# A mixture-of-experts stage with nine of its 65 token tiles computed by all experts

## The chip, the cores and the metric

One core of a Trainium2 chip runs the whole program. Its engines are TensorE (PE; PEld is its weight load), VectorE (DVE), ScalarE (ACT), GpSimd (POOL) and SyncE (SP), which here only issues transfers. Each engine works through its own instructions in order; they meet at semaphores. Matrix products land in PSUM, eight banks of 512 32-bit columns by 128 partitions; everything else on the chip is in SBUF; the expert regions and the results lie in the chip's outer memory. The metric is the device time of one execution in microseconds. All data here are 32-bit floats unless a row says bf16.

## What is computed

A small vision transformer on 128 images: patch tokens (64 a picture and a class token, 65 x 128 = 8320 tokens of 128 features), attention, a two-layer network with routing, attention again, and last the mixture, which the change is about:

```python
def _L1_ffn_ref(x, gate_w, gate_b, w1, b1, w2, b2):
    B, S, H, E, K = (8, 1024, 128, 8, 2)
    logits = jnp.einsum('bsh,he->bse', x, gate_w) + gate_b
    topk_vals, topk_idx = jax.lax.top_k(logits, K)
    topk_weights = jax.nn.softmax(topk_vals, axis=-1)
    mask = jax.nn.one_hot(topk_idx, E, dtype=topk_weights.dtype)
    weights = jnp.einsum('bske,bsk->bse', mask, topk_weights)
    h = jax.nn.relu(jnp.einsum('bsh,ehf->bsef', x, w1) + b1)
    expert_out = jnp.einsum('bsef,efh->bseh', h, w2) + b2
    return jnp.einsum('bseh,bse->bsh', expert_out, weights)
# ... earlier layers left out; then:
h = h + _L1_ffn_ref(_layernorm(h, axis=-1), gate_w, gate_b, w1, b1, w2, b2)
```

Each token goes through two of eight experts (128 to 256 features, relu, 256 to 128), weighted by a softmax over its two highest logits.

## The kernel before

The stage is `sparse_mixture`. It doesn't run all experts on all tokens: it sorts the tokens by expert in memory, once for the first choices (k = 0) and once for the second (k = 1), and then runs blocks of 256 sorted rows, each through one expert. The 8320 tokens are 65 tiles of 128, worked through in five groups of T = 13.

*Scatter part.* TensorE's program for group g is written out in this order: the logits of group g + 1 (`logits`, L1478, two rows of the trace per tile), turning that group's x into rows (`turn_x`, L1487, in four parts), the ranks of its tokens within their experts (`ranks`, L1494 and L1496), and then, for group g, the turned weights (`turn_weights`, L1507) and the base of the result (`bases`: h turned, L1516, plus weights times b2, L1520), again in four parts. The parts of `turn_x`, `turn_weights` and `bases` each take turns on two PSUM banks. ScalarE copies each out (L1596, L1605, L1613) and takes the one exponential (L1589). VectorE picks the experts (`choose`, L1681 to L1718) and the row numbers (`seat`, L1725 to L1734). GpSimd then sends the rows of each tile with one indirect transfer per choice (L1463): 65 x 2 = 130. The row buffers are used in turn by even and odd groups, so `copy_x` and `choose` of group g wait until the scatters of group g - 2 have landed (`sent`).

*Table.* Behind the last group VectorE works out which block belongs to which expert (L1741 to L1779); SP writes padding rows (L1411) as soon as the counts are there, and waits for the table and for all scatters.

*Block part.* There are NB = (8320 + 8 x 255) // 256 = 40 blocks per choice, 80 in all, with a ring of R = 4. Per block SP loads 256 rows (L1425); TensorE turns them (L1545), multiplies by w1 (`up`, L1555) and by w2 (`down`, L1564); ScalarE fetches the expert's weights (L1635) and does half of the relus, VectorE the other half, and VectorE weights the results (L1800). GpSimd sends the results to their tokens' rows with two indirect transfers a block (L1470), first choices to one array, second choices to another. Behind the load of the eighth block of k = 1, SP waits until all first-choice results have landed and fetches them in 13 pieces (L1431). In the end it fetches the second ones (L1436), VectorE adds both to the base (L1818, L1823), and the output is stored (L1439).

The piece of SP's block loop that the change rewrites reads, before:

```python
if k == 1 and isinstance(a.index, int) and a.index == 2 * R - 1:
    for i in range(R):
        sp.wait_ge(added[i], 32 * NB // R)
    for c in range(PIECES):
        sp.dma_start(over_tiles(xn, c), in_memory(acc[0], c)).then_inc(piece_in[c], 16)
```

## Time and profile before

| | us |
|---|---|
| median of 3 runs (2006.01 to 2008.24) | 2008.07 |
| the profiled execution | 2000.11 |
| its span, first to last instruction | 1998.1 |
| its mean granted TensorE clock, share of full speed | 0.921 |
| mixture stage, from its first instruction to the end | 1568.6 to 1998.1 |
| row scatters (L1463), first to last start | 1582.2 to 1746.0 |
| result scatters (L1470), first to last start | 1760.4 to 1970.4 |

The profile is one execution, so its times are set against 2000.11, and that execution lies 8 us under the median. Times in the rows are microseconds from the span's start. A 32-bit matmul stands as two instructions in the trace, so "x8" is four products. TensorE's clock has two levels here, 1.2 and 2.4 GHz; a granted clock of 0.50 is the lower, 1.00 the higher, and a value between is a stretch with some of each. In the answers on lines and on time, what stands in brackets at the end of a row is how long the engine was idle before it and what ended that.

### The profile page before, as it was taken

The page shows a single profiled execution, that of the slowest core. Times are in us where ns is not written, and L with a number is a line of the kernel's source. Part 1 is how long each engine was busy: PE and PEld are TensorE (multiplying, and loading weights), DVE is VectorE, ACT ScalarE, POOL GpSimd, SP SyncE. Part 2 cuts the span into 40 slices and gives each one's busy share as a digit, 9 for nine tenths or more (in the row PEclk, how much of TensorE's full clock was granted, in tenths as well). Part 3 has the DMA queues.
Part 4 walks back from the last instruction along what each step waited for, and adds up shares of the span by engine and source line. Part 5 has one row for each costly group of instructions (what it writes and reads, how often), then busy time and mean ns, then how long its engine had stood idle before and what let it go on. Part 6 is the DMA issues. An engine that isn't in the chain of part 4 may idle for free. (4 is left out here: it accounts for less than half of the span.)

```text
span 1998.1 us, 60392 instructions
## 1 busy us (share of the span) xinstructions
PE 1752.0 (88%) x24144; PEld 1275.8 (64%) x24144; DVE 1021.2 (51%) x2949; ACT 834.6 (42%) x2096; POOL 880.8 (44%) x1033
## 2 busy tenths in 40 slices
PE   8999987989999999879998899999997878388781
PEld 3444445667677676638774688888885667377671
DVE  0000036777777777746665455555553523055465
ACT  0000045656555555454445555555554312044340
POOL 0000004777777777700110233333332377757673
PEclk9999998999999999987999999999998755589796
DMA  9877700000000000030000000000000212233535
GB/s 379 329 311 291 287 1 2 4 3 3 3 3 3 3 3 3 4 94 1 1 1 1 2 3 3 2 2 2 2 2 2 60 53 74 74 104 107 170 110 195
DMA packets 68647, 134.75 MB, mean 67 GB/s; under 512 B 12693, under 2 KB 44445, under 8 KB 68413
## 3 DMA queue, kind: packets, MB, share of 16 engines
q1 hardware_dynamic: 57454, 110.68, 15.6%
q0 software_dynamic: 9280, 19.16, 2.9%
q8 instruction: 191, 3.13, 0.6%
q10 hardware_dynamic: 1678, 1.43, 0.2%
q14 instruction: 44, 0.35, 0.1%
HBM read 103.58 MB, written 27.66 MB: 66 GB/s over the span
## 5 line engine op out<-in xcount | busy, mean ns | idle before, releaser
L833 PE MATMUL ps<-xn,s_a_wqkv 128*128 128x260 f32 x1024 | 288.5, 405 | 13.2 <-ACT qk_a L579 8.3
L171 PE MATMUL ps<-x_chunk,s_w_tok 128*128 128x512 f32 x576 | 251.9, 598 | 6.5 <-DMA x_chunk<-in_x_main 6.5
L833 PEld LDWEIGHTS ps<-xn,s_a_wqkv 128*128 128x128 f32 x1024 | 175.7, 192 | 56.8 <-ACT qk_a L579 20.2
L171 PEld LDWEIGHTS ps<-x_chunk,s_w_tok 128*128 128x128 f32 x576 | 109.7, 192 | 147.4 <-issue 147.4
L1470 POOL DMA_INDIRECT out_rows<-pad_rows_m,block_goal_m x160 | 154.8, 967 | 69.8 <-issue 42.1
L551 POOL TENSOR_TENSOR prob_a<-e_a,inv_sum_a 128x512 f32<-128x512 f32 x64 | 66.7, 1042 | 246.9 <-DVE inv_sum_a L775 179.8
L652 ACT ACTIVATE e_a<-e_a 128x585 f32<-128x585 f32 (+1 forms) x128 | 85.2, 665 | 182.2 <-DVE e_a L744 93.7
L481 POOL MEMSET cls_queries_a<- 128x1040 f32 x2 | 1.9, 965 | 346.1 <-POOLq L222 346.1
L1463 POOL DMA_INDIRECT expert_rows<-rows_m,slot_i_m x130 | 125.4, 965 | 47.5 <-issue 39.3
L591 ACT ACTIVATE resT_a<-ps 128x260 f32<-128x260 f32 x256 | 84.7, 384 | 143.5 <-PE ps L850 120.5
L915 PE MATMUL ps<-s_a_wqkv,xn_pair_a 128*64 128x256 f32 x1024 | 138.4, 390 | 2.4 <-issue 1.0
L198 DVE SCALAR_TENSOR_TENSOR h<-ps,s_b_tok,s_pos 128x512 f32 (+1 forms) x16 | 11.3, 747 | 249.2 <-PE ps L179 249.2
L732 DVE TENSOR_REDUCE neg_max_a<-ps 128x8 f32<-128x520 f32 x128 | 89.5, 699 | 93.7 <-PE ps L811 93.7
L535 POOL TENSOR_TENSOR kept_a<-e_a,keep_a 128x585 f32<-128x585 f32 x64 | 87.2, 1363 | 75.4 <-issue 63.2
L873 PE MATMUL ps<-horner_a,probT_a 64*64 64x64 f32 x2048 | 108.9, 219 | 6.4 <-issue 6.4
L1846 ACT ACT_TABLE_LOAD x1 | 1.3, 1283 | 268.3 <-PEq L104 268.3
L883 PE MATMUL ps<-probT_a,horner_a 64*64 64x65 f32 x2048 | 109.0, 223 | 1.6 <-DVE horner_a L691 1.5
L873 PE MATMUL ps<-dv_a,probT_a 64*64 64x64 f32 x2048 | 105.7, 218 | 3.9 <-ACT dv_a L628 3.1
L1555 PE MATMUL ps<-pad_rows_m,rows_m 128*128 128x256 f32 x320 | 90.5, 408 | 18.6 <-issue 16.0
L1261 POOL TENSOR_TENSOR h<-h,mlp_gated 128x320 f32<-128x320 f32 x26 | 22.4, 862 | 186.5 <-DVE mlp_gated L1241 186.5
L579 ACT ACTIVATE qk_a<-ps 128x260 f32<-128x260 f32 x256 | 92.1, 388 | 28.2 <-PE ps L833 25.0
L883 PE MATMUL ps<-probT_a,cls_values_a 64*64 64x1 f32 x2048 | 91.5, 186 | 6.4 <-issue 6.4
(241 smaller groups left out, 4361.2 us busy)
## 6 DMA issues: line engine op xcount, KB each, us to landing
x_chunk<-in_x_main SPq DMA_DIRECT2D x96, 768.0 KB, 8.4
rows_m<-expert_rows SPq DMA_DIRECT2D x80, 130.0 KB
xn<-out_rows SPq DMA_DIRECT2D x13, 320.0 KB, 7.7
h<-out_rows SPq DMA_DIRECT2D x13, 320.0 KB, 6.9
out<-base_m SPq DMA_DIRECT2D x13, 320.0 KB, 8.8
out_rows<-pad_rows_m,block_goal_m POOLq DMA_INDIRECT x160
expert_rows<-pad_rows_m SPq DMA_DIRECT2D x4, 520.0 KB, 8.0
expert_rows<-rows_m,slot_i_m POOLq DMA_INDIRECT x130, 2.3
```

The source lines that it names most:

```text
L171: last = nc.tensor.matmul(ps[:, bank, :], w_tok[:, k, :], xb[:, s, k, :], start=(k == 0), stop=False)
L535: nc.gpsimd.tensor_tensor(columns(kept, t.even), columns(e_of(t), t.even), columns(keep, t.even), ALU.mult).then_inc(kept_done, 1)
L579: nc.scalar.activation(qk[:, t.j // 2, c, :], ps[:, QK_BANK[i], 0:QUAD], ACT.Identity if bias is not None else ACT.Copy, bias=bias[:, i:i ...
L652: nc.scalar.activation(columns(e_of(t), t.even), columns(e_of(t), t.even), ACT.Exp, scale=-SCALE)\
L732: last = nc.vector.tensor_reduce(neg_max[:, :, 0:CH], score(), AX.X, ALU.min)
L833: nc.tensor.matmul(ps[:, QK_BANK[i], 0:QUAD], w_qkv[:, c * P:(c + 1) * P], xn[:, t.h * QUAD:(t.h + 1) * QUAD], start=True, stop=True).then ...
L873: last = nc.tensor.matmul(ps[rows, 2 + n, col:col + DH], pt[rows, k, c, i, 1:SEQ], values[rows, i, c, :], start=True, stop=True)
L883: last = nc.tensor.matmul(ps[other, R_BANK[i], c * SEQ:c * SEQ + cols], values[rows, (t.j - 6) % 2, i, c, :], pt[rows, k, c, i, 0:cols], s ...
L915: last = nc.tensor.matmul(ps[b * DH:(b + 1) * DH, V_BANK, i * CH * DH:(i + 1) * CH * DH] .rearrange("p (c d) -> p c d", c=CH), xs[:, k, i ...
L1463: nc.gpsimd.indirect_dma_start(regions[k][:, :], bass.IndirectOffsetOnAxis(ap=slot_i[:, g % 2, t, k:k + 1], axis=0), rows[:, g % 2, t, 2 * ...
L1470: nc.gpsimd.indirect_dma_start(acc[g // NB][:, :], bass.IndirectOffsetOnAxis(ap=goal[:, g % R, half:half + 1], axis=0), ys[:, g % R, half, ...
L1555: nc.tensor.matmul(ps[:, 1 + 2 * (slot % 2) + f, 0:BLOCK_ROWS], wb[:, slot, f * P:(f + 1) * P], xt[:, slot % 2, :], start=True, stop=True) ...
```

## The change

The tokens are split. 56 tiles are sorted as before, now in four groups of T = 14. The other nine tiles ("dense") are computed in place by all eight experts, each result weighted by the token's weight for that expert, which is zero for six of them: three units of three tiles, 384 columns.

- Per unit: ScalarE copies x into a contiguous tile (`dense_x`); per expert TensorE makes two products of 384 columns (`dense_up`, banks 3 and 5) and six of 128 (`dense_down`, bank 7), ScalarE does two relus of 384 columns (`dense_relu`), and VectorE adds the result times its weight to the base, tile by tile (`dense_sum`). `dense_up` waits for the relu that last read its bank, `dense_down` for the relus and for the sum before.
- Logits, choice and weights of the nine dense tiles are worked out behind the first group (`dense_logits`, `choose_dense`); their bases are a fifth part of three tiles in groups 1 to 3.
- On TensorE unit g - 1 stands at the end of group g's work, and the ranks of group g + 1 now stand behind group g's bases instead of ahead of them. On VectorE sums 0 and 1 stand behind `seat` of groups 2 and 3, ahead of the counts and the table, and sum 2 stands behind the table.
- `turn_x`, `turn_weights` and `bases` have one PSUM bank each instead of two.
- GpSimd sends in the last group all 14 tiles' first choices and then their second ones; `sent` is counted by choice, and the loads of k = 0 wait for the first choices alone. The row scatters are 112.
- There are 35 blocks per choice. Block rows, weights and the dense buffers lie in the SBUF room of weights of earlier stages, no longer over the row buffers.
- Ahead of the first block, TensorE and SP wait for the last dense sum, and SP then stores the nine dense tiles' output. The first results come back in 8 pieces of 7 tiles, one behind the load of every second block from the ninth block of k = 1 on; the second results and the output move in 8 pieces too.

```diff
-    T = 13
-    G = tokens // (T * P)
-    assert G * T * P == tokens
-    SUBS = ((0, 4), (4, 7), (7, 10), (10, T))
+    T, G = 14, 4
+    TILES = tokens // P
+    UT = 3
+    U = (TILES - G * T) // UT
+    assert G * T + U * UT == TILES and U == G - 1
+    sorted_tokens = G * T * P
+    SUBS = ((0, 4), (4, 8), (8, 11), (11, T))
     S = len(SUBS)
-    TILES = G * T
-    PIECES = 13
-    PT = TILES // PIECES
+    PIECES = 8
+    PT = G * T // PIECES
+    DT = TILES - G * T
+    turn = {}
+    for g in range(G):
+        for s in range(S + (g > 0)):
+            turn[g, s] = len(turn)
+    N = UT * P
     K = 2
-    LB = -(-tokens // BLOCK_ROWS)
-    NB = (tokens + E1 * (BLOCK_ROWS - 1)) // BLOCK_ROWS
+    LB = -(-sorted_tokens // BLOCK_ROWS)
+    NB = (sorted_tokens + E1 * (BLOCK_ROWS - 1)) // BLOCK_ROWS
     R = 4
...
+        blk = [tile[:, 0:2 * ROW].rearrange("p (i c) -> p i c", c=ROW) for tile in block_room]
+        wb = [tile[:, i * WB:(i + 1) * WB] for tile in weight_room for i in range(2)]
+        xs = dense_room[0][:, 0:N]
+        d_hid = [tile[:, 0:N] for tile in dense_room[1:]]
...
-            for i in range(2):
-                sp.wait_ge(sent[i], 16 * K * T * len(range(i, G, 2)))
             sp.wait_ge(pads_in, 16 * (2 * K + K * E1))
             for k in range(K):
+                for i in range(2):
+                    sp.wait_ge(sent[i][k], 16 * T * len(range(i, G, 2)))
+                if k == 0:
+                    sp.wait_ge(d_summed, U * E1)
+                    sp.dma_start(out[0:tokens, :].rearrange("(p t) d -> p t d", t=TILES)[:, G * T:TILES, :],
+                                 base[:, G * T:TILES, :]).then_inc(stored, 16)
+
                 def step(j, at, k=k):
...
+                        sp.dma_start(blk[g % R][:, :, :], regions[k][bass.ds(row, BLOCK_ROWS), :]
+                                     .rearrange("(h p) c -> p h c", p=P)).then_inc(loaded[g % R], 16)
+                        c = (a.index - 2 * R) // 2
+                        if k == 1 and c >= 0 and a.index % 2 == 0 and c < PIECES:
+                            if c == 0:
+                                for i in range(R):
+                                    sp.wait_ge(added[i], 32 * len(range(i, NB, R)))
+                            sp.dma_start(over_tiles(xn, c), in_memory(acc[0], c)).then_inc(piece_in[c], 16)
                 straight(sp, NB, R, 0, 2 * R, step)
...
-                for s, (t0, t1) in enumerate(SUBS):
-                    pool.wait_ge(xt_sb, S * g + s + 1)
-                    for t in range(t0, t1):
-                        for k in range(K):
-                            nc.gpsimd.indirect_dma_start(
-                                regions[k][:, :],
-                                bass.IndirectOffsetOnAxis(ap=slot_i[:, g % 2, t, k:k + 1], axis=0),
-                                rows[:, g % 2, t, 2 * k:2 * k + ROW], None).then_inc(sent[g % 2], 16)
+                for choices in (((0, 1),) if g < G - 1 else ((0,), (1,))):
+                    for s, (t0, t1) in enumerate(SUBS):
+                        pool.wait_ge(xt_sb, S * g + s + 1)
+                        for t in range(t0, t1):
+                            for k in choices:
+                                nc.gpsimd.indirect_dma_start(
+                                    regions[k][:, :],
+                                    bass.IndirectOffsetOnAxis(ap=slot_i[:, g % 2, t, k:k + 1], axis=0),
+                                    rows[:, g % 2, t, 2 * k:2 * k + ROW], None).then_inc(sent[g % 2][k], 16)
...
-                    since(pe, xt_sb, q - 1)
+                    since(pe, xt_sb, q)
                     for t in range(t0, t1):
-                        last = nc.tensor.transpose(ps[:, 2 + q % 2, (t - t0) * P:(t - t0 + 1) * P],
+                        last = nc.tensor.transpose(ps[:, 2, (t - t0) * P:(t - t0 + 1) * P],
                                                    tile_of(xn, g * T + t), ident[:, :])
...
+                q = turn[g, s]
+                if s < S:
+                    pe.wait_ge(wt_done, g + 1)
+                else:
+                    pe.wait_ge(d_wt_done, 1)
+                since(pe, wtt_sb, q)
+                for i, (_, w) in enumerate(tiles_in(g, s)):
+                    last = nc.tensor.transpose(ps[0:E1, 6, i * P:(i + 1) * P], w, ident[:, :])
                 last.then_inc(wtt_ps, 1)
...
-                since(pe, base_sb, q - 1)
-                for t in range(t0, t1):
-                    nc.tensor.matmul(ps[:, 4 + q % 2, (t - t0) * P:(t - t0 + 1) * P], tile_of(h, g * T + t),
-                                     ident[:, :], start=(t == t0), stop=False)
+                q = turn[g, s]
+                tiles = tiles_in(g, s)
+                since(pe, base_sb, q)
+                for i, (tile, _) in enumerate(tiles):
+                    nc.tensor.matmul(ps[:, 4, i * P:(i + 1) * P], tile_of(h, tile), ident[:, :],
+                                     start=(i == 0), stop=False)
...
+            def dense_up(u, e):
+                if e == 0:
+                    pe.wait_ge(xs_in, u + 1)
+                for f in range(2):
+                    m = (u * E1 + e) * 2 + f
+                    since(pe, d_hid_sb, m - 1)
+                    nc.tensor.matmul(ps[:, 3 + 2 * f, 0:N], w_all[:, e, f * P:(f + 1) * P], xs,
+                                     start=True, stop=True).then_inc(d_up_ps, 1)
+
+            def dense_down(u, e):
+                n = u * E1 + e
+                pe.wait_ge(d_hid_sb, 2 * n + 2)
+                since(pe, d_summed, n)
+                for i in range(UT):
+                    for f in range(2):
+                        last = nc.tensor.matmul(ps[:, 7, i * D:(i + 1) * D],
+                                                d_hid[(2 * n + f) % 4][:, i * P:(i + 1) * P],
+                                                w_all[:, e, F1 + f * P:F1 + (f + 1) * P],
+                                                start=(f == 0), stop=(f == 1))
+                last.then_inc(d_y_ps, 1)
+
+            def dense_unit(u):
+                for e in range(E1 + 1):
+                    if e < E1:
+                        dense_up(u, e)
+                    if e:
+                        dense_down(u, e - 1)
 
             logits(0)
             turn_x(0)
             ranks(0)
+            dense_logits()
             for g in range(G):
                 if g + 1 < G:
                     logits(g + 1)
                     turn_x(g + 1)
-                    ranks(g + 1)
                 turn_weights(g, 0)
-                for s in range(S):
-                    if s + 1 < S:
+                for s in range(S + (g > 0)):
+                    if (g, s + 1) in turn:
                         turn_weights(g, s + 1)
                     bases(g, s)
+                if g + 1 < G:
+                    ranks(g + 1)
+                if g:
+                    dense_unit(g - 1)
...
+            pe.wait_ge(base_sb, len(turn))
+            pe.wait_ge(d_summed, U * E1)
...
+            def dense_x(u):
+                since(act, d_up_ps, 2 * E1 * u)
+                nc.scalar.activation(xs.rearrange("p (t q) -> p t q", q=P), tiles_of(xn, G * T + u * UT, UT),
+                                     ACT.Copy).then_inc(xs_in, 1)
+
+            def dense_relu(u):
+                for e in range(E1):
+                    n = u * E1 + e
+                    since(act, d_y_ps, n - 1)
+                    for f in range(2):
+                        act.wait_ge(d_up_ps, 2 * n + f + 1)
+                        nc.scalar.activation(d_hid[(2 * n + f) % 4], ps[:, 3 + 2 * f, 0:N], ACT.Relu,
+                                             bias=w_all[:, e, 2 * F1 + f:2 * F1 + f + 1]).then_inc(d_hid_sb, 1)
...
+            def dense_sum(u):
+                dve.wait_ge(d_wt_done, 1)
+                dve.wait_ge(base_sb, turn[u + 1, S] + 1)
+                for e in range(E1):
+                    n = u * E1 + e
+                    dve.wait_ge(d_y_ps, n + 1)
+                    since(dve, d_summed, n)
+                    for i in range(UT):
+                        at = G * T + u * UT + i
+                        last = nc.vector.scalar_tensor_tensor(
+                            out=base[:, at, :], in0=ps[:, 7, i * D:(i + 1) * D],
+                            scalar=d_wt[:, u * UT + i, e:e + 1], in1=base[:, at, :], op0=ALU.mult, op1=ALU.add)
+                    last.then_inc(d_summed, 1)
+
+            choose(0)
+            seat(0)
+            choose_dense()
+            for g in range(G - 1):
+                choose(g + 1)
+                seat(g + 1)
+                if g:
+                    dense_sum(g - 1)
...
+            dense_sum(U - 1)
```

The order of TensorE's instructions, ahead of the last group's logits. Names: `s_f_gate` the gate, `weights_m` the weights of a group, `s_f_b` b2, `s_f_all` all experts' weights, `s_a_wout` and `s_a_wout_sw` room of the dense buffers. Before, where group 2's bases end and the next logits follow:

```order
 L1516 MATMUL ps<-s_ident,h 128x128 x3
 L1520 MATMUL ps<-s_f_b,weightsT_m 128x128 x3
 L1478 MATMUL ps<-s_f_gate,xn 128x8 x13
 L1487 MATMUL ps<-s_ident,xn 128x128 x13
 L1494 MATMUL ps<-chosen_m,s_before 128x224
```

Now, in the same place:

```order
 L1585 MATMUL ps<-s_f_all,s_a_wout 128x128
 L1585 MATMUL ps<-s_f_all,s_a_wout_sw 128x128
 L1512 MATMUL ps<-s_f_gate,xn 128x8 x14
 L1521 MATMUL ps<-s_ident,xn 128x128 x14
 L1548 MATMUL ps<-s_ident,weights_m 8x128 x8
 L1556 MATMUL ps<-s_ident,h 128x128 x4
 L1560 MATMUL ps<-s_f_b,weightsT_m 128x128 x4
```

The last products of dense unit 0 stand ahead of the last group's logits, and the ranks that followed the turning have moved behind the bases.

TensorE where the scatter part ends and the first block begins. Before, the last bases and the block's turning, `rows_m` being the ring:

```order
 L1516 MATMUL ps<-s_ident,h 128x128 x3
 L1520 MATMUL ps<-s_f_b,weightsT_m 128x128 x3
 L1545 MATMUL ps<-s_ident,rows_m 128x128 x2
 L1555 MATMUL ps<-pad_rows_m,rows_m 128x256 x2
 L1545 MATMUL ps<-s_ident,rows_m 128x128 x2
```

Now the last bases, and the last unit's first products behind them:

```order
 L1556 MATMUL ps<-s_ident,h 128x128 x3
 L1560 MATMUL ps<-s_f_b,weightsT_m 128x128 x3
 L1576 MATMUL ps<-s_a_wout,s_f_all 128x384 x4
 L1585 MATMUL ps<-s_f_all,s_a_wout_sw 128x128
 L1585 MATMUL ps<-s_f_all,s_a_wt_t 128x128
```

A whole unit, 16 products of 384 columns and 48 of 128, has come between the last bases and the first block.

SP in the loop over the blocks of k = 1, each load with its register steps. Before:

```order
 L1425 DMA rows_m<-expert_rows1 128x2x130
 L1431 DMA xn<-out_rows0 128x640 x13
 L1422 TENSOR_LOAD block_row_m
 L1422 ISA x2
 L1425 ISA
```

Now:

```order
 L1457 DMA s_a1_wqkv<-expert_rows1 128x2x130
 L1464 DMA xn<-out_rows0 128x896
 L1454 TENSOR_LOAD block_row_m
 L1454 ISA x2
 L1457 ISA
 L1457 DMA s_f0_w1<-expert_rows1 128x2x130
```

Thirteen fetches in a row have become single ones between loads.

## Rows read from the trace of the kernel before

**Rows 1.** The page's chain of waits by line, in shares of the span.

```profile
POOL expert_rows L1463 6%; POOL out_rows L1470 4%; DMA out_rows<-pad_rows_m,block_goal_m 1%; PE ps L1555 1%; PE ps L1564 1%; DMA rows_m<-expert_rows 1%; SPq L1431 0%; DVE base_m L1823 0%; PE ps L1545 0%; DMA h<-out_rows 0%; PE ps L1478 0%; 
```

**Rows 2.** Answers by source line: count, ns min/median/max, first and last start; landing times of L1463.

```profile
L1463 POOL DMA_INDIRECT expert_rows<-rows_m,slot_i_m x130: 954/958/1443, 1582.2 to 1746.0; - x130
...
DMA to landing us min/median/max: 2.3/2.3/4.6
...
L1470 POOL DMA_INDIRECT out_rows<-pad_rows_m,block_goal_m x160: 952/958/1513, 1760.4 to 1970.4; - x160
```

**Rows 3.** GpSimd's timeline: start, length, instruction, idle before it.

```profile
1745.97 0.96 POOL L1463 DMA_INDIRECT expert_rows<-rows_m,slot_i_m  x1 [0.30 <-issue]
1760.35 0.95 POOL L1470 DMA_INDIRECT out_rows<-pad_rows_m,block_goal_m  x1 [13.42 <-DVE pad_rows_m L1800]
...
1883.51 0.96 POOL L1470 DMA_INDIRECT out_rows<-pad_rows_m,block_goal_m  x1 [7.33 <-DVE pad_rows_m L1800]
```

**Rows 4.** TensorE's waits, scatter part: total us, times, longest.

```profile
PE ps L1487 <- ACT rows_m L1596: 21.8, 5, 7.8
```

**Rows 5.** TensorE's timeline, second and last group.

```profile
1580.21 6.13 PE L1478 MATMUL ps<-s_f_gate,xn 128*128 128x8 f32 x26
1586.20 1.74 PE L1487 MATMUL ps<-s_ident,xn 128*128 128x128 f32 x7
...
1590.41 0.37 PE L1494 MATMUL ps<-chosen_m,s_before 128*128 128x224 bf16 x1 [0.17 <-DVE chosen_m L1698]
...
1591.84 1.02 PE L1507 MATMUL ps<-s_ident,weights_m 128*8 128x128 f32 x7
...
1604.31 6.15 PE L1478 MATMUL ps<-s_f_gate,xn 128*128 128x8 f32 x26
...
1705.87 0.80 PE L1507 MATMUL ps<-s_ident,weights_m 128*8 128x128 f32 x3
...
1709.54 0.80 PE L1507 MATMUL ps<-s_ident,weights_m 128*8 128x128 f32 x3
...
1714.89 1.65 PE L1520 MATMUL ps<-s_f_b,weightsT_m 8*128 8x128 f32 x6
```

**Rows 6.** ScalarE's timeline: the first two copies of rows in the second group.

```profile
1588.04 0.96 ACT L1596 ACTIVATE rows_m<-ps 128x512 f32<-128x512 f32 x2
```

**Rows 7.** TensorE's rows of the timeline in the block part.

```profile
1759.52 1.03 PE L1555 MATMUL ps<-pad_rows_m,rows_m 128*128 128x256 f32 x4
...
1760.39 0.38 PE L1545 MATMUL ps<-s_ident,rows_m 128*128 128x128 f32 x2
...
1760.61 1.06 PE L1564 MATMUL ps<-rows_m,pad_rows_m 128*128 128x128 f32 x8
...
1761.50 1.03 PE L1555 MATMUL ps<-pad_rows_m,rows_m 128*128 128x256 f32 x4
```

**Rows 8.** Stretches: length, busy PE, PEld, DVE, ACT, POOL, granted clock, DMA share, GB/s.

```profile
1605.00:1630.00 25.00, 19.95 (x99) 17.91 (x100) 6.33 (x54) 5.18 (x11) 19.04 (x20) 0.57 0.16 54
1702.00:1716.00 14.00, 14.00 (x58) 12.10 (x58) 0.00 (x0) 3.18 (x7) 10.65 (x12) 0.50 0.35 104
1762.00:1770.00 8.00, 8.00 (x58) 7.39 (x57) 6.11 (x26) 4.43 (x8) 6.17 (x7) 1.00 0.43 120
1800.00:1862.00 62.00, 50.35 (x300) 43.22 (x300) 33.12 (x134) 23.68 (x43) 47.06 (x50) 0.92 0.35 101
1851.00:1862.00 11.00, 8.52 (x30) 6.67 (x29) 3.67 (x14) 2.66 (x5) 8.33 (x9) 0.53 0.31 91
```

**Rows 9.** SP's timeline: issues.

```profile
1688.40 18.49 SPq L1411 DMA_DIRECT2D expert_rows<-pad_rows_m  x16
...
1863.57 8.16 SPq L1431 DMA_DIRECT2D xn<-out_rows  x13
...
1972.88 7.21 SPq L1436 DMA_DIRECT2D h<-out_rows  x13
```

**Rows 10.** VectorE's groups of the whole stage: the scaling of results.

```profile
L1800 DVE TENSOR_SCALAR pad_rows_m<-ps,block_own_m 128x128 f32<-128x128 f32 x160 | 48.4, 344 | 2.5 <-PE ps L1564 2.3 <-issue 0.2
```

More of the change, by code:

```diff
@@ L1349, in sparse_mixture @@
         wtt_ps, wtt_sb, base_ps, base_sb = sem("wT_ps_m"), sem("wT_sb_m"), sem("base_ps_m"), sem("base_sb_m")
-        sent = [sem(f"sent_m{i}") for i in range(2)]
+        sent = [[sem(f"sent_m{i}_{k}") for k in range(K)] for i in range(2)]
         pads_made, counts_done, pads_in = sem("pads_made_m"), sem("counts_m_s"), sem("pads_in_m")
@@ L1518, in bases @@
+                for i, (tile, _) in enumerate(tiles):
+                    nc.tensor.matmul(ps[:, 4, i * P:(i + 1) * P], tile_of(h, tile), ident[:, :],
+                                     start=(i == 0), stop=False)
                 pe.wait_ge(wtt_sb, q + 1)
-                for t in range(t0, t1):
-                    last = nc.tensor.matmul(ps[:, 4 + q % 2, (t - t0) * P:(t - t0 + 1) * P],
-                                            wtt[:, q % 2, t - t0, :], b2[0:E1, :], start=False, stop=(t == t1 - 1))
+                for i in range(len(tiles)):
+                    last = nc.tensor.matmul(ps[:, 4, i * P:(i + 1) * P], wtt[:, q % 2, i, :], b2[0:E1, :],
+                                            start=False, stop=(i == len(tiles) - 1))
@@ L1522, in bases, with dense_logits @@
                 last.then_inc(base_ps, 1)
+            def dense_logits():
+                for i in range(DT):
+                    last = nc.tensor.matmul(ps[:, 5, i * E1:(i + 1) * E1], tile_of(xn, G * T + i), gate_w[:, :],
+                                            start=True, stop=True)
+                last.then_inc(d_l_ps, 1)
+            def dense_up(u, e):
[6 more added lines that the diff above has]
+                                     start=True, stop=True).then_inc(d_up_ps, 1)
@@ L1544, in turn_block @@
                 for half in range(2):
-                    last = nc.tensor.transpose(turned(slot)[:, half * P:(half + 1) * P], blk[:, slot, half, X_AT[k]],
+                    last = nc.tensor.transpose(turned(slot)[:, half * P:(half + 1) * P], blk[slot][:, half, X_AT[k]],
                                                ident[:, :])
@@ L1591, in copy_x @@
             def copy_x(g):
-                since(act, sent[g % 2], 16 * K * T * (g // 2))
+                for k in range(K):
+                    since(act, sent[g % 2][k], 16 * T * (g // 2))
                 for s, (t0, t1) in enumerate(SUBS):
@@ L1702, in choose @@
                 chained(nc.vector.tensor_scalar(wsum[:, sl, :], eg[:, sl, :], 1.0, None, ALU.add))
-                since(dve, sent[g % 2], 16 * K * T * (g // 2))
+                for k in range(K):
+                    since(dve, sent[g % 2][k], 16 * T * (g // 2))
                 settle()
```

156 lines of the change are left out of this document (100 added, 56 removed).

## The prediction

> **What bounds the kernel now.** The change lies in the last stage, so I read it in this order. The page's chain of waits [rows 1] puts two GpSimd lines first: L1463, the scatters of token rows to their experts, and L1470, the scatters of results. The answers by source line [rows 2] give their number and median (958 ns each) and their first and last start. From those, L1463 starts every (1746.0 - 1582.2)/129 = 1.27 us. The timeline of GpSimd [rows 3] shows the hand-over: the last L1463 scatter starts at 1745.97 and takes 2.3 us to land, so rows are released at 1748.3; the first L1470 scatter follows at 1760.35, 12.1 us later. Within the blocks the pitch is 0.96 + 0.30 = 1.26 us, two scatters per block, broken once: ahead of 1883.51 GpSimd was idle for 7.33 us instead of the usual 0.30, 7.0 us too long. The SP timeline [rows 9] shows why: 13 fetches of the first results (8.16 us of issuing) stand in front of the next block load.
>
> So in that stage GpSimd is the bound and TensorE is second, and how far second decides this case. TensorE works from 1568.6 to 1716.5 [rows 5], waiting 21.8 us of it for ScalarE's copies [rows 4]: about 126 us of work for 65 tiles, finished 32 us before rows are released. Its slack is thus some 54 us, waits included.
>
> **Savings, all on the bound path.** The result scatters go from 160 to 140: 20 x 1.26 = 25.2 us less. The piecewise fetch removes the 7.0 us hole: one fetch (7/5 of an old one) goes out every second block, 5 us apart, and issues in 0.63 us (8.16/13) [rows 9], while loads run up to four blocks ahead. I take the hole as gone; what stays of it is a rival below. The tail from the last fetch (1972.88) to the end at 1998.1 is 25.2 us of moving 65 tiles in and out; 56 tiles give 21.7, so 3.5 us less. Together **-35.7 us** behind the first result scatter. The row scatters go from 130 to 112, and the last 14 no longer hold the first blocks: 32 x 1.27 = 41 us less on GpSimd alone. Whether that counts depends on who is ready last.
>
> **What is ready last: TensorE.** Its program is in order, and three dense units stand in it: one ahead of group 3's logits, one behind group 3's ranks, one just ahead of the first block (orders above). I add its pieces, each from a row.
> - Logits: 13 tiles take 1586.20 - 1580.21 = 5.99 us [rows 5], 0.461 a tile; 56 + 9 tiles: 30.0 us, as before.
> - Turning x: there is now one PSUM bank instead of two, so each of four parts waits for ScalarE's copy of the part before. The first copy starts 1588.04 - 1586.20 = 1.84 us behind the logits [rows 5, 6]; one tile more makes it 1.95. Then come three rounds of a copy (0.96/2 = 0.5), turning (4, 3, 3 tiles at 1.74/7 = 0.25) and two hand-overs of 0.1: 1.7 + 1.45 + 1.45. That is 6.55 us a group, 26.2 for four.
> - Ranks: 1591.84 - 1590.41 = 1.43 us [rows 5], 1.5 with 14 tiles: 6.0.
> - Bases: a round of three tiles takes 1709.54 - 1705.87 = 3.67 us at the half clock [rows 5], 1.22 a tile. The first group ran at 12.47/13 = 0.96 (1591.84 to 1604.31), and the granted clock over 1702 to 1716 was 0.50 [rows 8]. I take the half clock: 17.1 us for 14 tiles, 20.8 for 17. One bank instead of two adds two bare copies with their hand-overs, 0.7 each. So 18.5 + 3 x 22.2 = 85.1; 1.1 less for the last group, which starts right behind a dense unit: 84.
> - Dense units: a 32-bit matmul stands as two rows. In the blocks at full clock four rows of 256 columns take 1760.39 - 1759.52 = 0.87, and eight of 128 take 1761.50 - 1760.61 = 0.89 [rows 7]: 0.85 ns a column and row. One expert on 384 columns needs 4 rows of 384 (1.31 us) and 12 of 128 (1.33): 2.64. Eight make 21.1. A unit begins at the half clock. How long that lasts no row shows for such work: the bounds are nothing and the 11 us from 1851 to 1862, where the blocks ran at 0.53 after a pause [rows 8], so 0 to 5 us lost. I take 2.2, in the middle. The last product waits for the VectorE sum before it: three multiply-adds, bounded by the 344 ns two-row scaling [rows 10], 1.0 us and 0.1 of hand-over. Earlier sums hide behind the next expert's 1.31 us. So 24.4 a unit, **73.2** for three.
>
> Sum: 30.0 + 26.2 + 6.0 + 84 + 73.2 = 219.4 us. From 1568.6 that is 1788.0, and the last sum ends at 1789.1. The same addition gives ranks 3 at about 1718, so group 3's scatters, which GpSimd could have begun at 1585 + 84 x 1.27 = 1692 (1585 is 1582.2, 0.5 for a logits tile and 8.05 - 5.64 us from logits to the end of ranks), wait 27 us for TensorE. They end near 1756, the padding writes (18.49 us of issuing [rows 9], released by the sum of unit 1 near 1744) near 1766: all ahead of 1789. ScalarE's 48 new relus and VectorE's 72 sums (at 0.5, as its copies, and 0.34 us, some 24 us each over the stage) run beside TensorE: over 1605 to 1630 both engines were busy 5 to 6 of 25 us [rows 8]. The choice of the dense tiles, for nine tiles at most the 6.3 us that VectorE is busy there for a group, runs under the second logits and would cost as much without them. The new rooms for rows and weights move no more bytes.
>
> **From release to first result scatter.** All engines now wait for the last sum: TensorE by name, and SP before its first load. With them stands the store of the nine dense tiles, issued in front of load 0: 0.6 us, and its 590 KB share the engines with the load, at worst the difference between the median and the longest landing of a scatter, 2.3 us [rows 2]; I take 0.8. Before, 12.1 us; now 13.5. TensorE idles some five microseconds there, so the cold start of the blocks stays. First result scatter: 1789.1 + 13.5 = 1802.6 instead of 1760.35: **+42.3 us**. Net 42.3 - 35.7 = **+6.6**, of which I give back 1 for bases at full clock behind ranks, as 1591.84 to 1604.31 shows: +5.6. On the profiled execution (2000.1 us around a span of 1998.1) that is 2005.7. That execution lay 8 us under the median of 2008.07, so on the median it is **2013.7 us**.
>
> **Rivals.**
> *The clock stays up (faster).* If TensorE keeps the full clock from the first dense unit on, bases of groups 2 and 3 cost 17 x 0.96 + 1.5 = 17.8 (-4.4 and -3.2) and two units lose no ramp (-4.4): 12 us less, 2001.7. For it: the first group did run 10 us of bases at full clock. Against: 1702 to 1716, TensorE busy 14 of 14 us, stayed at 0.50 [rows 8]. Faster by over 0.2% from 9.6 us less on. With all groups at full clock and no ramps it would be near 1992.
>
> *The clock does not come up (slower).* A dense unit cycles through three banks with hand-overs to two engines, and where TensorE paused between blocks the granted clock fell to half: 0.53 over 1851 to 1862 against 1.00 over 1762 to 1770 [rows 8]. If each unit ran at 1.2 GHz throughout, it would cost 21.1 + 21.1 + 1.1 = 43.3 instead of 24.4: +57 us, 2071. Against it: over 1800 to 1862, with TensorE busy 50 of 62 us, the clock was 0.92 on the mean. The Trainium skill, on its page "TensorE: Matmul & The Clock Gate", section "A second HAM failure mode: psum-queue depth-cycling", says that cycling through PSUM banks leaves small idle gaps between groups of matmuls and makes the clock swing between its two levels; by that rule this rival would be the forecast. The trace of the blocks agrees only where the gaps were microseconds long.
>
> *The pieces starve the blocks (slower).* Each piece stands in one queue with the loads. If it delays loads beyond their lead, the 7 us hole comes back: 2021. Against: after the hole, loads and scatters of the old kernel shared the engines without another one.
>
> *It does what it says (much faster).* If dense work were hidden, 98 scatters would end at 1585 + 98 x 1.27 = 1709.5, release near 1711: 12 + 1711 = 1723, 37 us earlier than 1760.35, and with the savings 1935. TensorE would need 78 us less work than I count; the dense products alone are 63 at full clock.
>
> **How the numbers follow.** Forecast (TensorE becomes the bound and eats the savings) 0.65, its own range 2004 to 2024: 0 to 5 us of ramp per dense unit, one us per group of bases either way, up to 2.3 for the store, and not all at one end. Clock stays up 0.17, clock stays down 0.07, starved blocks 0.08, hidden 0.03. A difference under 0.2% (4 us) can't be told from none. Of the forecast's 0.65 I put 0.40 above 2012.1, 0.20 between, 0.05 below; the slow rivals add 0.15, the fast ones 0.20, of which 0.02 falls within. So faster 0.23, same 0.22, slower 0.55. The range 1996 to 2029 leaves out hidden work, the low clock and the far end of the high one.
>
> **What would show it.** Right: TensorE all but without a gap from 1568 to about 1789, GpSimd idle some 27 us ahead of the last group's scatters and 30 us or more ahead of its first result scatter near 1803, no hole near the change of choices. Wrong: a dense unit far from 24 us, bases well under 22 us a group, the first result scatter before 1790, or a hole of microseconds beside the fetches. If GpSimd scatters all 112 rows without a pause, the whole argument on TensorE falls.

## The result, and the profile after

| | before | after |
|---|---|---|
| median of 10 runs, us | 2005.1 (2000.79 to 2008.5) | 2013.79 (2011.65 to 2017.43) |
| ratio, 95% interval | | 1.0047 (1.0035 to 1.0059) |
| profiled execution, us | 2000.11 | 2014.42 |
| its span, us | 1998.1 | 2012.6 |
| first logits | 1568.6 | 1571.8 |
| first result scatter, from the first logits | 191.8 | 238.9 |
| from the first result scatter to the end | 237.75 | 201.95 |

The changed kernel is slower by 0.47%, 7 to 12 us. One more execution of it, at 2020.93 us, is not among the ten. Before the mixture stage nothing was changed; the 3.2 us by which the profile of after reaches that stage later are a difference between two executions: the profiles of the nine variants below reach it at 1570.6 to 1575.6, and the profiled execution of before lies 5 us under its own median. In the stage, 47.1 us are lost ahead of the first result scatter and 35.8 gained behind it.

The page's chain of waits by line, after. It answers to [rows 1], where two lines of GpSimd led:

```profile
PE ps L1633 3%; PE ps L1642 3%; PE ps L1576 2%; PE ps L1556 2%; PE ps L1585 2%; PE ps L1560 2%; POOL out_rows L1504 2%; PE ps L1512 1%; PE ps L1623 1%; PE ps L1548 1%; PE ps L1521 1%; DMA h<-out_rows 0%; ACT rows_m L1676 0%; PE ps L1530 0%; 
```

Of the lines named here, L1576 and L1585 are the two products of the dense units, L1556 and L1560 the bases, L1512 the logits, L1548 and L1521 the turning of weights and features, L1530 the ranks; L1623, L1633 and L1642 are the turning and the two products of the blocks. The row scatters (now L1497) are no longer among the leading lines; the result scatters are L1504.

TensorE's timeline after (start, length, instruction, idle before it): the first row of each piece of its program. It answers to [rows 5].

```profile
1571.77 6.58 PE L1512 MATMUL ps<-s_f_gate,xn 128*128 128x8 f32 x28 [1.47 <-PEq L222]
...
1603.72 1.06 PE L1548 MATMUL ps<-s_ident,weights_m 128*8 128x128 f32 x4
...
1623.12 0.38 PE L1528 MATMUL ps<-chosen_m,s_before 128*128 128x240 bf16 x1
...
1637.78 1.06 PE L1548 MATMUL ps<-s_ident,weights_m 128*8 128x128 f32 x4
...
1661.41 0.38 PE L1528 MATMUL ps<-chosen_m,s_before 128*128 128x240 bf16 x1
...
1663.04 3.78 PE L1576 MATMUL ps<-s_a_wout,s_f_all 128*128 128x384 f32 x8
...
1686.50 6.50 PE L1512 MATMUL ps<-s_f_gate,xn 128*128 128x8 f32 x28
...
1699.46 1.06 PE L1548 MATMUL ps<-s_ident,weights_m 128*8 128x128 f32 x4
...
1723.07 0.38 PE L1528 MATMUL ps<-chosen_m,s_before 128*128 128x240 bf16 x1
...
1724.71 5.07 PE L1576 MATMUL ps<-s_a_wout,s_f_all 128*128 128x384 f32 x8
...
1749.52 0.60 PE L1548 MATMUL ps<-s_ident,weights_m 128*8 128x128 f32 x4
...
1771.14 5.49 PE L1576 MATMUL ps<-s_a_wout,s_f_all 128*128 128x384 f32 x8
```

The distance from the first row of a piece to that of the next is the cost of the piece: bases 19.4, 23.6, 23.6 and 21.6 us, dense units 23.5, 24.8 and 25.7 (the last product ends at 1796.8). TensorE's waits inside this chain, in total us, times and longest, answer to [rows 4]:

```profile
PE ps L1521 <- ACT rows_m L1676: 11.0, 12, 1.5
...
PE ps L1548 <- ACT weightsT_m L1690: 3.7, 4, 1.1
PE ps L1585 <- DVE base_m L1882: 3.2, 3, 1.1
PE ps L1556 <- ACT base_m L1698: 2.6, 5, 0.6
```

Three of them, 17.3 us together, are waits for ScalarE to empty a single PSUM bank.

GpSimd's timeline after, at the two places where it idles long, and the view of its result scatters by line (count, ns, first and last start); these answer to [rows 2, 3]:

```profile
1726.70 0.96 POOL L1497 DMA_INDIRECT expert_rows<-rows_m,slot_i_m  x1 [26.62 <-DVE slot_i_m L1839]
...
1810.65 0.96 POOL L1504 DMA_INDIRECT out_rows<-pad_rows_m,block_goal_m  x1 [48.35 <-DVE pad_rows_m L1957]
```

```profile
L1504 POOL DMA_INDIRECT out_rows<-pad_rows_m,block_goal_m x140: 954/958/1705, 1810.7 to 1988.7; - x140
```

GpSimd, the bound of the kernel before, waits 26.6 us ahead of the last group and 48.4 us ahead of the results. The results themselves go out at a pitch of (1988.7 - 1810.7)/139 = 1.28 us without a hole.

SP's timeline after: the padding writes, the store of the dense tiles, the first block load, and the first of the eight pieces between block loads (compare [rows 9]):

```profile
1751.69 17.91 SPq L1438 DMA_DIRECT2D expert_rows<-pad_rows_m  x16
1797.80 0.35 SPq L1447 DMA_DIRECT2D out<-base_m  x1
1798.91 1.85 SPq L1457 DMA_DIRECT2D s_f_w<-expert_rows  x2
...
1901.34 0.34 SPq L1464 DMA_DIRECT2D xn<-out_rows  x1
```

TensorE by stretches after (length, busy, granted clock, DMA share, GB/s), which answers to [rows 8]: bases, ranks and a dense unit, logits and turning, bases, ranks and a unit, bases, a unit.

```profile
1638.00:1661.40 23.40, 21.76 (x85) 0.50 0.17 55
1661.40:1686.50 25.10, 24.02 (x145) 0.94 0.14 46
1686.50:1699.50 13.00, 10.28 (x45) 0.70 0.17 55
1699.50:1723.00 23.50, 21.86 (x86) 0.50 0.01 4
1723.00:1749.50 26.50, 25.45 (x144) 0.88 0.13 44
1749.50:1771.00 21.50, 19.83 (x87) 0.66 0.46 134
1771.00:1797.00 26.00, 24.74 (x130) 0.88 0.00 1
```

The stretches of the dense units, their starts included, had 0.88 to 0.94, most of it the level of 2.4 GHz; the bases ran at 1.2 GHz (0.50), but for the start of the last group's, right behind a unit.

### The profile page after: what moved, and what is told of

It is laid out like the page before. It is cut to its first block and busy times, and to the rows that moved or that the text cites. A ratio compares the mean times of both kernels' runs of the same rounds, so it can differ in the third digit from the quotient of the medians.

```text
span 2012.6 us, 60691 instructions
## 1 busy us (share of the span) xinstructions
PE 1808.5 (90%) x24369; PEld 1306.3 (65%) x24369; DVE 1022.2 (51%) x2945; ACT 852.5 (42%) x2121; POOL 844.8 (42%) x995
## 5 line engine op out<-in xcount | busy, mean ns | idle before, releaser
L833 PE MATMUL ps<-xn,s_a_wqkv 128*128 128x260 f32 x1024 | 289.3, 406 | 13.4 <-ACT qk_a L579 8.0
L1504 POOL DMA_INDIRECT out_rows<-pad_rows_m,block_goal_m x140 | 136.4, 974 | 90.9 <-DVE pad_rows_m L1957 57.2
L1497 POOL DMA_INDIRECT expert_rows<-rows_m,slot_i_m x112 | 108.0, 964 | 77.4 <-DVE slot_i_m L1839 44.4
L198 DVE SCALAR_TENSOR_TENSOR h<-ps,s_b_tok,s_pos 128x512 f32 (+1 forms) x16 | 11.3, 747 | 249.6 <-PE ps L179 249.6
L1633 PE MATMUL ps<-pad_rows_m,s_a_wqkv 128*128 128x256 f32 x280 | 77.9, 403 | 21.7 <-issue 20.0
```

Of the source, the lines that this page charges most:

```text
L833: nc.tensor.matmul(ps[:, QK_BANK[i], 0:QUAD], w_qkv[:, c * P:(c + 1) * P], xn[:, t.h * QUAD:(t.h + 1) * QUAD], start=True, stop=True).then ...
L1497: nc.gpsimd.indirect_dma_start(regions[k][:, :], bass.IndirectOffsetOnAxis(ap=slot_i[:, g % 2, t, k:k + 1], axis=0), rows[:, g % 2, t, 2 * ...
L1504: nc.gpsimd.indirect_dma_start(acc[g // NB][:, :], bass.IndirectOffsetOnAxis(ap=goal[:, g % R, half:half + 1], axis=0), ys[:, g % R, half, ...
L1633: nc.tensor.matmul(ps[:, 1 + 2 * (slot % 2) + f, 0:BLOCK_ROWS], wb[slot][:, f * P:(f + 1) * P], xt[:, slot % 2, :], start=True, stop=True) ...
```

## The experiments

The theory is the prediction's: TensorE's program, worked through in order, ends last ahead of the blocks, and the time follows its length. Its rivals are that the late scatters of the last group are what costs (A), that the dense units lie beside the scatters and cost nothing (B), and, for the size, the clock. Ratios are to the kernel before, run beside each kernel; the changed kernel's own is 1.0047, and 0.1% is 2 us.

**One expert in eight.** `for e in range(E1)` becomes `range(DE)` in the dense units, with the counts that follow from it:

```diff
+    DE = 1
-                for e in range(E1 + 1):
-                    if e < E1:
+                for e in range(DE + 1):
+                    if e < DE:
```

> The changed kernel with one expert of eight in each of its three dense units; the products of the other seven are left out, so this is no full mixture. Theory (TensorE's chain in order, from the first logits to the last dense sum, sets when the blocks start): 3 x 7 experts x 2.63 us = 55 us come off it, and the time falls from about 1.005 of the kernel before to 0.977 (1959 us). Rival A (the 27 us for which GpSimd waits before the last group's scatters are the cost; the ranks of that group, which stand behind one dense unit now, come 37 us earlier here): minus 27 us, 0.991. Rival B (the dense units lie beside the scatters and cost nothing): no change, 1.005.

Measured: 0.9777 (0.9762 to 0.9792), 1959.46 us. GpSimd's timeline of this kernel at the first result scatter:

```profile
1753.66 0.96 POOL L1505 DMA_INDIRECT out_rows<-pad_rows_m,block_goal_m  x1 [9.85 <-DVE pad_rows_m L1958]
```

Its first logits start at 1572.95, so the result scatters begin 180.7 us behind them in place of 238.9. The whole of the expected 55 us shows in the time (1.0047 - 0.9777 is 54 us). B is out, and so is A, which would have given 27.

**Ranks ahead.** Only the order on TensorE is changed, so that GpSimd gets each group earlier:

```diff
                     bases(g, s)
+                    if s == 1 and g + 1 < G:
+                        ranks(g + 1)
-                if g + 1 < G:
-                    ranks(g + 1)
```

> The changed kernel with each next group's ranks moved ahead, from behind the bases of a group to behind the second of its pieces of bases; nothing else is changed. Theory (TensorE's chain): the same instructions in another order, so the time stays within 3 us of the changed kernel (ratio 1.003 to 1.006), though GpSimd gets each group's rows some 10 us earlier (the last group some 12 us) and its 27 us wait shortens by that. Rival A (the late scatters of the last group are the cost): 10 to 13 us faster, ratio about 0.999.

Measured: 1.0039 (1.0025 to 1.0052). GpSimd's timeline of this kernel, at the same two places:

```profile
1715.47 0.96 POOL L1497 DMA_INDIRECT expert_rows<-rows_m,slot_i_m  x1 [18.98 <-DVE slot_i_m L1839]
...
1809.04 0.96 POOL L1504 DMA_INDIRECT out_rows<-pad_rows_m,block_goal_m  x1 [58.52 <-DVE pad_rows_m L1957]
```

The wait ahead of the last group is 7.6 us shorter, and the next one 10.2 longer: the idle time moved along GpSimd, while the kernel's time stayed (its interval and the changed kernel's overlap). A is out for the second time: the 27 us for which GpSimd idles cost nothing here. TensorE's chain, from the first logits to the store of the dense tiles, is 222.7 us in this trace in place of 226.0; what became shorter is its bases (see the next experiment).

**Two PSUM banks again.** Bank numbers go back to `2 + q % 2`, `4 + q % 2` and `6 + q % 2`, and waits are added where a dense unit uses the same bank:

```diff
-                    since(pe, xt_sb, q)
+                    since(pe, xt_sb, q - 1)
-                since(pe, wtt_sb, q)
+                since(pe, wtt_sb, q - 1)
+                since(pe, d_summed, E1 * (g - 1))
-                since(pe, base_sb, q)
+                since(pe, base_sb, q - 1)
+                pe.wait_ge(d_gap_done, 1)
...
                     pe.wait_ge(xs_in, u + 1)
+                    pe.wait_ge(xt_sb, S * min(u + 1 + 2, G))
+                    pe.wait_ge(base_sb, turn[u + 1, S] + 1)
```

> The changed kernel with two PSUM banks again for each of the turned features, the turned weights and the bases, with waits where the dense units use the same banks. TensorE's waits for ScalarE's copies in the scatter part are 11.0 us (features), 3.7 (weights) and 2.6 (bases), 17.3 in all. Theory (TensorE's chain): 12 to 17 us faster than the changed kernel, ratio 0.996 to 0.999. Rival B (something other than TensorE's chain ends last): ratio unchanged at 1.005.

Measured: 0.9927 (0.9911 to 0.9942), 1989.08 us. The sign is the theory's, the size is not: 24 us off the changed kernel, where 12 to 17 were expected. The groups of TensorE's instructions over the scatter part show it (count, busy us, mean ns, idle before). First the changed kernel:

```profile
L1556 PE MATMUL ps<-s_ident,h 128*128 128x128 f32 x130 | 36.2, 450 | 2.6 <-ACT base_m L1698 2.6
L1560 PE MATMUL ps<-s_f_b,weightsT_m 8*128 8x128 f32 x130 | 33.7, 430 | 0.0
...
L1521 PE MATMUL ps<-s_ident,xn 128*128 128x128 f32 x56 | 16.3, 438 | 11.0 <-ACT rows_m L1676 11.0
...
L1548 PE MATMUL ps<-s_ident,weights_m 128*8 128x128 f32 x56 | 13.5, 381 | 3.7 <-ACT weightsT_m L1690 3.7
```

The same four with two banks, and the wait for the bases ahead of a dense unit:

```profile
L1580 PE MATMUL ps<-s_a_wout,s_f_all 128*128 128x384 f32 x96 | 40.0, 548 | 0.8 <-ACT base_m L1702 0.8
L1558 PE MATMUL ps<-s_ident,h 128*128 128x128 f32 x130 | 34.0, 418 | 0.0
...
L1562 PE MATMUL ps<-s_f_b,weightsT_m 8*128 8x128 f32 x130 | 27.5, 367 | 0.0
...
L1521 PE MATMUL ps<-s_ident,xn 128*128 128x128 f32 x56 | 14.1, 428 | 2.5 <-ACT rows_m L1680 2.5
...
L1549 PE MATMUL ps<-s_ident,weights_m 128*8 128x128 f32 x56 | 11.3, 350 | 1.1 <-DVE base_m L1886 1.1
```

Waits fall from 17.3 to 4.4 us (2.5 + 0.8 + 1.1). And the same instructions take less time: 2.2, 6.2, 2.2 and 2.2 us less in these four lines. In one piece of the second group, four products with the turned weights (eight rows), they stand as 2.07 us in the changed kernel and as 1.15 here:

```profile
1642.66 2.07 PE L1560 MATMUL ps<-s_f_b,weightsT_m 8*128 8x128 f32 x8
```

```profile
1629.51 1.15 PE L1562 MATMUL ps<-s_f_b,weightsT_m 8*128 8x128 f32 x8
```

The granted clock over the bases goes with it. With two banks it was 0.69, 0.59 and 0.97 in groups 1, 2 and 3 (the stretches below, which are this kernel's); in the changed kernel the stretches of the same bases, shown above, had 0.50, 0.50 and 0.66.

```profile
1626.00:1644.30 18.30, 18.30 (x86) 0.69 0.17 55
...
1680.40:1700.00 19.60, 19.60 (x86) 0.59 0.11 35
...
1725.00:1742.00 17.00, 15.95 (x91) 0.97 0.46 135
```

That the second bank itself raised the clock is not shown. The kernel of the experiment before, with single banks and only the ranks moved, also ran its bases faster than the changed kernel. Its products with the turned weights, and the stretch of its third group's bases with ranks among them (0.50 in the changed kernel):

```profile
L1560 PE MATMUL ps<-s_f_b,weightsT_m 8*128 8x128 f32 x130 | 30.1, 392 | 0.0
```

```profile
1700.80:1723.90 23.10, 21.04 (x103) 0.65 0.05 18
```

And the kernel before, with two banks, had 0.50 in its last bases [rows 8]. So the clock of the bases moved with the banks in one pair of kernels and with the place of the ranks in another; what decides it stays open.

The Trainium skill, page "Perfetto Trace Analysis", section "Matmuls", asks that independent groups of matmuls rotate through different PSUM banks, so that emptying one lies beside the next group's products. The traces agree on the waits: with two banks about 13 us of them went. Nearly as much again went with the shorter instructions.

**Two banks for the turned features alone**, to tell waits from clock (shown in part; a wait is added where a dense unit uses the second bank):

```diff
-                    since(pe, xt_sb, q)
+                    since(pe, xt_sb, q - 1)
-                        last = nc.tensor.transpose(ps[:, 2, (t - t0) * P:(t - t0 + 1) * P],
+                        last = nc.tensor.transpose(ps[:, 2 + q % 2, (t - t0) * P:(t - t0 + 1) * P],
```

> The changed kernel with two PSUM banks for the turned features alone; weights and bases keep one. In e3 the stretch from the first logits to the last dense product was 28 us shorter, of which the waits for ScalarE explain 14; there bases ran at a granted clock of 0.59 to 0.97, in the changed kernel at 0.50 to 0.66. Theory (waits only, for this part): of the 11.0 us of waits for the turned features 8.5 go, ratio 1.0005. Rival (a chain with fewer waits is also granted the higher clock sooner): 13 to 20 us, ratio 0.995 to 0.998, with bases above 0.6.

Measured: 0.9987 (0.9979 to 0.9996), 12 us off the changed kernel, between the two. Its trace gives the chain from the first logits to the store of the dense tiles 10.6 us less (215.4 in place of 226.0). The waits for the features fall from 11.0 to 2.5, which is 8.5, and the line that turns them from 16.3 to 14.1 us busy:

```profile
L1560 PE MATMUL ps<-s_f_b,weightsT_m 8*128 8x128 f32 x130 | 33.7, 430 | 0.0
...
L1521 PE MATMUL ps<-s_ident,xn 128*128 128x128 f32 x56 | 14.1, 427 | 2.5 <-ACT rows_m L1677 2.5
```

The bases are as long as in the changed kernel, at granted clocks of 0.50, 0.50, 0.50 and 0.63 in the four groups. So the 10.6 are the waits and 2.2 us that turning costs when it is cut into pieces: in the first group two parts of four tiles stand as 1.10 and 1.14 us, and eight tiles in one go as 1.95. The rival falls for this part: fewer waits in the turning did not bring the clock. In the kernel with two banks everywhere, 12.9 us of waits and 2.2 of turning leave 10.6 in the bases and the turned weights (2.2 + 6.2 + 2.2): 25.7 of the 27.9 by which its chain was shorter. There the granted clock was higher; here it was not.

**No dense tiles.** What is left of the change when all 65 tiles are sorted:

```diff
-    T, G = 14, 4
-    UT = 3
+    T, G = 13, 5
+    UNITS = (0, 0, 0, 0, 0)
```

with ranks and banks as in the kernel before, and 13 pieces for the 65 tiles.

> The changed kernel without the dense tiles: all 65 tiles sorted in five groups of 13, ranks and PSUM banks as before, so that what is left of the change is the last group's first choices ahead of its second ones, the first results fetched piecewise, and the block buffers in another place. Theory: the hole of 7 us among the result scatters goes, and of the last 13 second-choice scatters (13 x 1.27 = 16.5 us) the part that fits the 13 us between GpSimd's last scatter and its first result scatter: 20 us off the kernel before, ratio 0.990. Rival (the blocks wait for something other than the last scatter, the table or the pad rows): the hole alone, minus 7 us, 0.9965.

Measured: 0.9896 (0.9882 to 0.9911), 1982.01 us. GpSimd's timeline of this kernel at the hand-over, to be set beside [rows 3]:

```profile
1747.92 0.96 POOL L1499 DMA_INDIRECT expert_rows<-rows_m,slot_i_m  x1 [0.30 <-issue]
1749.19 0.96 POOL L1506 DMA_INDIRECT out_rows<-pad_rows_m,block_goal_m  x1 [0.30 <-DVE pad_rows_m L1956]
```

The 13.4 us of idle time are gone: results follow row scatters without a gap. Then the two halves of it, each alone.

**Pieces only.** `for choices in ((0, 1),)` for every group, and the first loads wait for all scatters.

> The kernel of e4_no_dense (65 tiles sorted, no dense tiles) with the last group's choices in the old order, first and second in turn, and the first block loads behind all of them: of the change only the piecewise fetch of the first results and the place of the block buffers are left. Theory: the 7 us hole among the result scatters is all that goes, ratio 0.9965 (0.9955 to 0.998). Rival (the pieces among the block loads cost as much as the hole, or the gain of e4 comes from here): 1.000, or 0.990.

**First choices only.** The 13 fetches go out together behind the eighth load again.

> The kernel of e4_no_dense with the first results fetched in one go behind the eighth block load, as before; the last group's first choices still go first. Theory: the 13 us that GpSimd had idle between its last scatter and its first result scatter are filled, and the hole stays: ratio 0.9935 (0.992 to 0.995). With e5 the two parts add up to e4 (0.9896). Rival (all of e4's gain is this part): 0.990.

Measured: 0.9961 (0.9948 to 0.9975) for the pieces and 0.9938 (0.9924 to 0.9951) for the order: 7.8 and 12.4 us, 20.2 together, and 20.8 in one kernel. In the second one the hole is back, on GpSimd's timeline:

```profile
1878.77 0.96 POOL L1505 DMA_INDIRECT out_rows<-pad_rows_m,block_goal_m  x1 [8.56 <-DVE pad_rows_m L1955]
```

So these two parts of the change are good for 20.8 us, and the dense tiles, with the single banks and late ranks that came with them, cost 1.0047 - 0.9896 or 30 us; 24 of these went when the banks were doubled again.

**Five dense tiles.** If TensorE is too long by nine tiles, fewer should pay:

```diff
-    T, G = 14, 4
-    UT = 3
+    T, G = 12, 5
+    UNITS = (0, 1, 1, 1, 2)
```

> Five dense tiles in place of nine (60 tiles sorted in five groups of 12; one dense tile behind each of groups 1 to 3, two behind group 4), two PSUM banks as in e3_two_banks, and each next group's ranks behind the second piece of bases. Theory (the longer of TensorE's chain and GpSimd's scatters decides): against e3 the chain loses 4 of 9 dense tiles, 4 x 8.1 = 32 us; against e4 GpSimd sends 10 fewer rows' scatters and 12 fewer result scatters (12 x 1.27 = 15 us of these behind the first one); the first result scatter comes about as early as in e4, so 15 us off e4: ratio 0.982 (0.978 to 0.988). Rival (TensorE still ends last, since one tile at a time costs more for each tile): 0.988 to 0.992.

Measured: 0.9867 (0.985 to 0.9884). That lies in the theory's range but nearer to the rival, and the trace is the rival's. TensorE's timeline, one expert of a unit of one tile and the last product:

```profile
1642.02 0.61 PE L1587 MATMUL ps<-s_a_wout,s_f_all 128*128 128x128 f32 x4
...
1643.24 0.61 PE L1587 MATMUL ps<-s_a_wout,s_f_all 128*128 128x128 f32 x4
...
1748.58 0.39 PE L1596 MATMUL ps<-s_f_all,s_a_wout_sw 128*128 128x128 f32 x2
```

An expert of one tile takes 1.22 us where the expectation had 8.1/8 = 1.0, and the last product ends at 1749.0, behind GpSimd's last row scatter (start 1737.6). TensorE ends last again.

**Three and two.** The same five tiles in two units:

```diff
-    UNITS = (0, 1, 1, 1, 2)
+    UNITS = (0, 3, 0, 0, 2)
```

> The kernel of e7_five_dense with its five dense tiles in two units, three tiles behind group 1 and two behind the last group, in place of 1, 1, 1 and 2. In e7 GpSimd never waits between its row scatters, and TensorE's last product ends at 1749.6, 11 us behind GpSimd's last row scatter; a unit of one tile takes 12.4 us there, of two 17.3, in the changed kernel one of three 25. Theory (TensorE's chain ends last in e7): 25 + 17 for 3 x 12.4 + 17, 12 us less, of which 10 to 12 show before the pad rows and GpSimd's first choices end last: ratio 0.981 (0.979 to 0.983). Rival (pad rows or GpSimd's row scatters end last in e7): 0.9867, no change.

Measured: 0.9817 (0.9791 to 0.9842), 1963.0 us (five runs, 1960.33 to 1971.1). That is the theory's range, though the interval reaches a little past it; the rival's 0.9867 lies outside. SP's timeline at the release of the blocks, and GpSimd's at the first result:

```profile
1734.25 0.35 SPq L1453 DMA_DIRECT2D out<-base_m  x1
```

```profile
1747.16 0.96 POOL L1510 DMA_INDIRECT out_rows<-pad_rows_m,block_goal_m  x1 [7.88 <-DVE pad_rows_m L1970]
```

The blocks are released at 1734.25, GpSimd's last row scatter starts at 1738.32, and the first result scatter follows the release by 12.9 us: TensorE's chain still sets it, but GpSimd's row scatters are now only 7.88 us from doing so. In all seven kernels with dense tiles the first result scatter starts 12.6 to 13.3 us behind the store of the dense output, while the chain ahead of that store goes from 161.9 us (this kernel) to 226.0. This version beats both kernels, by 1.8% and 2.3%.

## Why the prediction was right

It named the bound, the place and the sign, and slower by over 0.2% was its likeliest case. The experiments bear the mechanism out. Piece by piece, in us:

| step | predicted | measured |
|---|---|---|
| logits, 65 tiles | 30.0 | 29.8 |
| turning the features, four groups | 26.2 | 26.5 |
| ranks | 6.0 | 6.6 |
| bases | 84 | 88.3 |
| dense units | 73.2 (24.4 each) | 74.0 (23.5, 24.8, 25.7) |
| TensorE's chain | 219.4 | 225.1 |
| last sum to first result scatter | 13.5 | 12.9 |
| first result scatter, against before | +42.3 | +47.1 |
| behind it | -35.7 | -35.8 |
| net in the stage | +6.6, then +5.6 | +11.3 |

*The chain.* That it ends last is shown twice, by taking work out of it (54 us back for 55 taken) and by moving work inside it (no change). The term that was mis-sized is the bases, by 4.3 us: I gave two bare copies a group to the single bank, 1.4 us. The trace shows, for a group with a dense piece, 1.06 us for the first copy of turned weights and 0.58 for the last copy of bases, and a round of three tiles takes 4.02 us between them (in the second group 1649.57 to 1653.59) where [rows 5] had 3.67. The 1 us given back for bases at full clock behind ranks did not come: groups 0 to 2 ran their bases at the lower clock, and only the last, right behind a dense unit, began at the higher one.

*The dense units.* 2.63 us for an expert where 2.64 was taken, and the ramp between the bounds. The slow rival, units at the lower clock, had a rule behind it. The three units had a granted clock of 0.94, 0.88 and 0.88, their starts included. The Trainium skill, page "TensorE: Matmul & The Clock Gate", section "A second HAM failure mode: psum-queue depth-cycling", tells of a bf16 kernel with 512 columns that cycles through banks, and would have the clock swing here; the trace disagrees for these units, whose only wait over half a microsecond is the 1.05 us for VectorE ahead of the last expert's second products.

*The clock stays up.* The fast rival needed bases at full clock behind a unit. After the first unit the clock was 0.70 over logits and turning and 0.50 over the bases. The rival was wrong in this kernel, but with two banks the bases had 0.59 to 0.97 and part of that gain came, and a little of it came with the ranks moved: the prediction took the clock of that part as given, while it moves with the program around the bases.

*The pieces.* They starved nothing: 7.8 us gained alone, the hole's 7.0 and a little more.

*It does what it says.* Its price was wrong. I let the first result scatter follow the release by 12 us, at 1723; but GpSimd still has the last 14 second choices, 17.7 us, to send ahead of it, so it could start at 1727 (1585 + 112 x 1.27) at the earliest. The kernel without dense tiles shows this order: results start right behind the last second choice. For the same reason "41 us less on GpSimd alone" counts too much, since only what fits the 13 us gap is hidden.

*The absolute time* is closer (2013.7 against 2013.79) than the difference: 5.6 us were forecast and 8.7 came between the medians. That is luck: the median of three runs, 2008.07, lay 3 us above that of ten, and made up for it.

## What to carry to other kernels

Before work is moved from the engine that bounds a stage to another one, add up the other's in-order program in that stage, with its waits: here TensorE looked free for 54 us, and 74 us of dense products with what they took along made it the bound. Look also at what the new work takes from the old: giving three PSUM banks back to it brought 24 of the 30 us. Where two engines share a stage, the number of units moved is a size to tune until both end together: with two banks each, nine tiles in three units gave 0.7%, five in two units 1.8%, and none 1.0%.

## What was not expected of the hardware

- The clock of the bases moved with the program around them. With two banks each, the same 65 products with turned weights (130 rows) took 27.5 us in place of 33.7, at granted clocks of 0.59 to 0.97 against 0.50 to 0.66 in the three later groups. Doubling the banks for the features alone took 8.5 us of waits away and left them at 33.7. Keeping the single banks and moving only the ranks gave 30.1. The clock was not varied by itself: that it is the cause of the shorter products rests on the two standing side by side, and what raised it is not shown.
- A run of transposes cut in two costs about 0.3 us more than in one go (two of four tiles 1.10 and 1.14 us, one of eight 1.95), beside the wait at the cut.
- A dense unit of one tile costs 1.22 us for an expert, of three tiles 2.63, both once the clock is up: 0.88 a tile in place of 1.22.
